# Attention: where VectorE's late additions, join and output additions stand, the split of the maxima, and the place of their transpose

## What was changed

VectorE's odd additions of steps 13 and 15, made after steps 17 and 21, move after step 25, to the other five. The join of the chunk before moves from step 2 to step 0, the inversion from 5 to 4, and TensorE's sums from 4 to 3. The second pair of output additions, both after step 25, is made one at a time, before steps 22 and 24. Three half-wide maxima steps move from the last chunk to the second: 36 and 29 maxima in place of 33 and 32. In the last chunk of a head with maxima, the second value group begins at step 24 with the products 13 to 17, then comes the transpose of the maxima (`TURN` 24, before 22), then the products 18 to 25; ScalarE keeps the transposed row after step 25, as before.

```diff
-EARLY = 7
-MAXES = {"short": (0, [0] * 13), "second": (0, [1, 1, 1, 2] * 6 + [1, 2]), "mid": (T + EARLY, [1] * 26),
-         "last": (5 * T + EARLY, [(j + 1) * 32 // 22 - j * 32 // 22 for j in range(22)] + [0] * 4)}
+EARLY = 10
+MAXES = {"short": (0, [0] * 13), "second": (0, [(j + 1) * 36 // 26 - j * 36 // 26 for j in range(26)]), "mid": (T + EARLY, [1] * 26),
+         "last": (5 * T + EARLY, [(j + 1) * 29 // 22 - j * 29 // 22 for j in range(22)] + [0] * 4)}
 SHORT_AT, WIDE_AT = {6: 0, 12: 7}, {12: 0, 25: 13}
-ODD_AT = {12: [3, 5, 7, 9, 11], 17: [13], 21: [15], 25: [17, 19, 21, 23, 25]}
+ODD_AT = {12: [3, 5, 7, 9, 11], 25: [13, 15, 17, 19, 21, 23, 25]}
+LAST_AT = {12: 0, 24: (13, 17), 25: 18}
...
-TURN = 22
+TURN = 24
...
-            def add(h, c, r):
-
-                dve.wait_ge(inv_done, h * CHUNKS + (c + 2))
-                dve.wait_ge(o_prod, outs(h, c, r) + 2)
-                for q in range(2 * r, 2 * r + 2):
+            def add(h, c, r, part=None):
+
+                if not part:
+                    dve.wait_ge(inv_done, h * CHUNKS + (c + 2))
+                    dve.wait_ge(o_prod, outs(h, c, r) + 2)
+                for q in range(2 * r, 2 * r + 2) if part is None else (2 * r + part,):
...
                     if behind:
-                        if j == 2:
+                        if j == 0:
                             join(*behind)
-                        if j == 5:
+                        if j == 4:
                             invert(*behind)
                         if j == (8 if kind == "short" else 12):
                             add(*behind, 0)
-                        if j == (11 if kind == "short" else 25) and kind != "second":
+                        if kind == "short" and j == 11:
                             add(*behind, 1)
+                        if kind in ("mid", "last") and j in (22, 24):
+                            add(*behind, 1, (j - 22) // 2)
...
-                    if kind == "last" and not final and j == TURN + AHEAD:
+                    if kind == "last" and not final and j == T - 1:
                         keep_top(h + 1)
...
-                    if kind == "last" and not final and j == TURN:
-                        top_turn(h + 1)
                     if behind:
-                        if j == 4:
+                        if j == 3:
                             sums(*behind)
...
-                    group = SHORT_AT if kind == "short" else WIDE_AT
+                    group = SHORT_AT if kind == "short" else LAST_AT if kind == "last" and not final else WIDE_AT
                     if j in group:
                         if group[j] == 0 and kind == "short":
                             pe.wait_ge(v_loaded[b], (h - b) * 8 + 16)
-                        values(kind, g, h, b, c, group[j], j)
+                        if isinstance(group[j], tuple):
+                            values(kind, g, h, b, c, *group[j])
+                        else:
+                            values(kind, g, h, b, c, group[j], j)
+                    if kind == "last" and not final and j == TURN:
+                        top_turn(h + 1)
```

## What the kernel has to compute

```python
q = jnp.concatenate([q_c, _rope(q_r)], axis=-1)
k = jnp.concatenate([k_c, jnp.broadcast_to(_rope(k_r), (b, NUM_HEADS, s, ROPE_HEAD))], axis=-1)
attn = jax.nn.softmax(jnp.einsum('bhqd,bhkd->bhqk', q, k) * scale, axis=-1)
o = jnp.einsum('bhqk,bhkd->bhqd', attn, v).transpose(0, 2, 1, 3).reshape(b, s, NUM_HEADS * UP_HEAD)
x = o @ w_o + residual
```

## Baseline

| | us |
|---|---|
| time before, median of 3 runs (4467.2 to 4473.31) | 4468.38 |
| the profiled execution's own time | 4468.01 |
| its span | 4466.4 |
| TensorE matmuls busy | 3758.4 (84%) |
| VectorE busy | 2625.5 (59%) |
| ScalarE busy | 1672.0 (37%) |
| GpSimd busy | 1129.8 (25%) |

### Its profile

One profiled execution on the slowest core, in us unless ns is written; L12 is line 12 of the kernel. 1 busy time (PEld: TensorE's weight loads), 2 busy tenths in 40 slices (PEclk: granted clock), 3 DMA queues, 4 the chain that ended last, 5 costly groups with the idle time before them and its releaser, 6 DMA issues. The chain is left out here.

```text
span 4466.4 us, 68659 instructions
## 1 busy us (share of the span) xinstructions
PE 3758.4 (84%) x20052; PEld 2774.2 (62%) x20052; DVE 2625.5 (59%) x4544; ACT 1672.0 (37%) x2699; POOL 1129.8 (25%) x1018
## 2 busy tenths in 40 slices
PE   4999557789999999999999999996599995993381
PEld 3888433256666656666666566664499993993371
DVE  4878546577767676776767767534433345444264
ACT  2777323123333433334334343442433332320250
POOL 0000000023333333333333343441133331002315
PEclk8999879679999999999999999997799997995696
DMA  2233037510010101001010010000311112542474
GB/s 101 107 119 110 31 112 253 126 38 4 16 30 5 40 5 40 6 4 40 5 40 6 6 40 5 3 0 1 96 52 56 56 47 95 183 153 95 136 212 117
DMA packets 166159, 289.43 MB, mean 65 GB/s; under 512 B 47155, under 2 KB 143781, under 8 KB 156914
## 3 DMA queue, kind: packets, MB, share of 16 engines
q1 hardware_dynamic: 155148, 256.98, 18.4%
q0 software_dynamic: 10864, 30.67, 2.2%
HBM read 214.88 MB, written 72.97 MB: 64 GB/s over the span
## 5 line engine op out<-in xcount | busy, mean ns | idle before, releaser
L1148 ACT ACTIVATE at_P<-at_S 128x512 f32<-128x512 f32 x1352 | 808.1, 598 | 1005.9 <-PE at_S L1195 881.7
L1038 DVE TENSOR_REDUCE at_part<-at_T 128x512 f32 (+1 forms) x1092 | 737.6, 689 | 437.9 <-PE at_T L1172 431.7
L1023 POOL TENSOR_TENSOR at_even<-at_even,at_P 128x512 f32<-128x512 f32 x568 | 737.6, 1299 | 722.2 <-ACT at_P L1148 703.1
L1210 PE MATMUL at_UR<-at_P,at_V 128*64 128x512 f32 x2496 | 597.3, 596 | 0.0
L1195 PE MATMUL at_S<-at_Qhi,at_Khi 98*128 (+1 forms) x1248 | 523.9, 420 | 1.6 <-ACT at_P L1148 1.6
L1195 PE MATMUL at_S<-at_Qlo,at_Khi 98*128 (+1 forms) x1248 | 488.6, 392 | 0.0
L1195 PE MATMUL at_S<-at_Qhi,at_Klo 98*128 (+1 forms) x1248 | 488.2, 391 | 0.0
L1051 DVE TENSOR_TENSOR at_odd<-at_odd,at_P 128x512 f32<-128x512 f32 x560 | 472.6, 844 | 24.6 <-ACT at_P L1148 7.5
L1172 PE MATMUL at_T<-at_Khi,at_Qhi 98*128 (+1 forms) x1092 | 433.2, 406 | 36.9 <-DVE at_part L1038 36.9
L1020 POOL TENSOR_TENSOR at_even<-at_P 128x512 f32<-128x512 f32 x56 | 71.8, 1282 | 1517.7 <-ACT at_P L1148 1480.1
L1210 PEld LDWEIGHTS at_UR<-at_P,at_V 128*64 128x64 f32 x2496 | 183.2, 137 | 359.8 <-issue 347.7
(11 more groups left out here) (311 smaller groups left out, 6897.8 us busy)
## 6 DMA issues: line engine op xcount, KB each, us to landing
ga_adj<-in_adj_dram SPq DMA_DIRECT2D x26, 1664.0 KB, 6.9
ca_adj<-in_adjT_dram SPq DMA_DIRECT2D x26, 1664.0 KB
ed_rows<-combine SPq DMA_DIRECT2D x52, 512.0 KB, 3.6
es_w<-in_L_ffn_W_dram SPq DMA_DIRECT2D x64, 256.0 KB
qc<-lu_hilo SPq DMA_DIRECT2D x32, 416.0 KB, 3.1
kc<-lu_hilo SPq DMA_DIRECT2D x32, 416.0 KB, 3.2
slots_in<-rt_zero POOLq DMA_DIRECT2D x11, 768.0 KB, 14.0
es_x<-slots_in SPq DMA_DIRECT2D x32, 264.0 KB
```

Of the source, the lines that this page charges most:

```text
L1023: pool.tensor_tensor(even[:, :], even[:, :], Pr[slot_p(kind, j)][:, :], ALU.add).then_inc(even_sum, 1)
L1038: dve.tensor_reduce(part[:, at, n:n + 1].rearrange("p a t -> p (a t)"), Tp[slot][:, :], AX.X, ALU.max).then_inc(top_part, 1)
L1148: act.activation(Pr[slot_p(kind, j)][:, :], Sp[slot_s(kind, j)][:, :], ACT.Exp, scale=SCALE).then_inc(expd, 1)
L1210: done = pe.matmul(Up[half * UP:(half + 1) * UP, :], V[b][:, j, :], Pr[slot_p(kind, j)][:, :], start=(j < 2), stop=(j >= T - 2))
```

## A guess before measuring

TensorE at full clock was taken to bound the attention stage. Saving 59 us from the late additions and 7 from the transpose, less about 8 given back, made net 58 us less: 4,410 us, range 4,385 to 4,442.

## Timing with the edit

Run time went down by 1.6%.

| | before | after |
|---|---|---|
| median, us | 4470.85 (4 runs, 4467.2 to 4482.12) | 4404.24 (4 runs, 4398.72 to 4405.09) |
| span of the profiled execution, us | 4466.4 | 4397.1 |
| TensorE matmuls busy, us | 3758.4 | 3738.3 |
| VectorE busy, us | 2625.5 | 2588.3 |

The ratio is 0.9844, with a 95% interval of 0.9824 to 0.9864: 1.56% faster. The medians lie 66.6 us apart, the two profiled spans 69.3 us. The two other engines' busy times hardly move (ScalarE 1672.8, GpSimd 1124.5). VectorE runs as many instructions as before (4544) and is 37 us less busy: the 560 odd additions of one line of the kernel have become shorter, 844 ns to 723 ns in the mean. Added up, the durations of all VectorE's instructions fall by 63 us; neighbouring ones overlap in the trace, and the busy time counts an overlap once.

The account below looks back on a forecast made before the run.

Parts of the forecast that it names:

- TensorE sets the pace, and the late additions stall it: Attention stage: TensorE bounds; VectorE's odd additions at steps 17 and 21 of wide chunks leave it idle 0.71 and 0.47 us.
- seven additions fit into the value group: Second value group of a wide chunk: seven odd additions need about 5.0 us and fit into its 6.22 us.
- The rival by which they would run at 1.80 us each there too: Second value group: seven additions take 12.6 us, overrun it by 6 us, kernel near 4,660 us; chance of slower 0.04.
- 1.4 us in each of 42 wide chunks, 59 us: Late additions' stalls, six wide chunks in seven heads: 0.71 + 0.47 us and about 0.1 each saved per chunk.
- The transpose inside the group, 7 us: Transpose of the maxima: its wait, 6.3 us in six heads, is covered inside the value group, 7 us over seven.
- 8 us are given back: About 8 us lost: 36 maxima crowd the second chunk; the maxima row has only eight value products to land.

## Review

### Why the prediction was right, and where its terms were off

**The main cause.** The kernel took 4404.24 us after and 4470.85 us before, and the cause of nearly all of it is where VectorE makes the odd additions of steps 13 and 15. With only these two put back after steps 17 and 21, the changed kernel took 4468.98 us (ratio to the kernel before 0.9996, interval 0.9986 to 1.0006); with only these two moved in the kernel before, it took 4413.66 us (0.9872). In a mid chunk, one of four alike among the six wide chunks of a head, the addition at step 17 or 21 starts 0.03 to 0.04 us after one of GpSimd's and takes 1.80 us; in the value group, where GpSimd is idle, it takes 0.72 us. An extra 1.1 us is more than the two buffers of maxima products take up, so TensorE idles before the next maxima product.

**It is the length beside GpSimd, not the place.** A reduction of 0.68 us put at the same two steps of the changed kernel left a mid chunk at 39.31 us and the kernel at 4407.3 us. And in a kernel with both late additions put back, where GpSimd's addition was cut to 0.20 us beside the first, the first took 0.71 us with no stall and the second, beside a full one of 1.28 us, took 1.79 us with a stall of 0.85 us. The page "SBUF — State Buffer" of the Trainium skill, section "Who interferes with whom", has the rule: a VectorE instruction with two SBUF inputs contends with a GpSimd instruction that reads SBUF, and `tensor_reduce` on trn2 never does. The runs agree, with 1.80 against 0.71 us for the addition and 0.68 us for the reduction beside a full GpSimd addition.

**"TensorE sets the pace, and the late additions stall it": right.** So was "seven additions fit into the value group": they took 5.04 us of its 6.22, and the join ended before the next chunk's first maxima product started. The rival by which they would run at 1.80 us each there too, for 4,660 us, did not come: GpSimd was idle for 8.77 us around that group.

**"1.4 us in each of 42 wide chunks, 59 us": the sum came out right by luck.** Moved alone, the late additions took 1.73 us off each mid chunk (164.17 to 157.25 us for four), but 1.15 off the last and 0.53 off the second chunk, 8.6 us a head and 60 us in seven. Two errors cancelled.

The first error is the size of a mid chunk's stall. The prediction took the idle time shown, 0.71 and 0.47 us, and 0.1 for each late product's own length. But where products follow each other without a wait, the recorded end of one lies 0.16 us behind the start of the next, so the idle time shown is that much too short. Counted from start to start, the two late products began 1.10 and 0.87 us after the one before, where 0.23 us is usual, and the instruction behind each began another 0.34 us later, again in place of 0.23: 1.74 us in all.

```profile
1970.38 0.39 PE L1195 MATMUL at_S<-at_Qlo,at_Khi 98*128 x1
...
1971.48 0.50 PE L1172 MATMUL at_T<-at_Khi,at_Qhi 98*128 x1 [0.71 <-DVE at_part L1038]
...
1971.82 1.03 PE L1231 MATMUL at_UR<-at_wo,at_Us 128*128 x4
```

The second error is the count: the prediction took the additions as long in all six wide chunks, and they take 1.80 us in the four mid chunks only. In the second and the last chunk, where some steps have more than one maximum, they meet GpSimd's at other distances. This is, from the kernel before, the later of the late additions of a second chunk, then the earlier one of a last chunk with the stall behind it:

```profile
1270.18 0.68 DVE L1051 TENSOR_TENSOR at_odd<-at_odd,at_P 128x512 f32<-128x512 f32 x1
...
1270.25 1.76 POOL L1023 TENSOR_TENSOR at_even<-at_even,at_P 128x512 f32<-128x512 f32 x1 [1.19 <-ACT at_P L1148]
...
1473.12 1.28 POOL L1023 TENSOR_TENSOR at_even<-at_even,at_P 128x512 f32<-128x512 f32 x1 [0.94 <-ACT at_P L1148]
...
1473.65 1.30 DVE L1051 TENSOR_TENSOR at_odd<-at_odd,at_P 128x512 f32<-128x512 f32 x1
...
1475.61 0.50 PE L1169 MATMUL at_T<-at_Khi,at_Qhi 98*128 98x256 f32 x2 [0.98 <-DVE at_part L1035]
```

In the second chunk VectorE's addition started first, took 0.68 us, and GpSimd's became the long one, with 1.76 us. In the last chunk the first addition took 1.30 us, the other 0.75. So it was in six of the seven heads. In the first head both additions of the second chunk started 0.17 us after GpSimd's and took 1.67 us, and there this chunk took 43.96 us, not 41.87; with the two additions moved alone it took 41.38. The figures that the prediction was built on could have told: of the 29.1 us that TensorE waited idle for maxima from 1200 to 2776 us of the trace, about six heads, 27.1 lie in 23 mid chunks with 1.18 us each, though the prediction took them as agreeing with a stall in every wide chunk.

**"The transpose inside the group, 7 us": right.** With it put back ahead of the group the last chunk took 42.90 us in place of 41.86, 1.04 a head, 7.3 us in seven.

**"8 us are given back" by the maxima crowded into the second chunk and the late row of maxima: wrong in size.** This is the step that made 4,410 of what was 4404. The row cost nothing: the short chunk, whose scores need it, took 17.57 us before and after, and moving the transpose returned its full wait. The three maxima moved made the second chunk about 1.2 us longer and the last about 1.05 us shorter (the difference of the runs with and without the other parts, not a run of its own): about 1 us over seven heads.

**Left out of the sum: 4 us.** The join at step 0 and the output additions one by one took 0.30 us off the second and 0.27 us off the last chunk, and nothing off the mid chunks, whose one maximum a step leaves VectorE 0.22 us idle each time. The ledger of a head is then −8.6 for the late additions, −1.0 for the transpose, −0.6 for join and outputs, and about +0.2 for the maxima, which is the remainder: 10.0 us.

**The parts don't simply add.** With the late additions back, a mid chunk of the changed kernel took 41.44 us, where the kernel before took 41.04: one of its single output additions (0.47 us) stands right behind the later of the late additions, whose stall went from 0.47 to 0.84 us. The last chunk is the other way round: moving the late additions out of it saved 1.15 us in the kernel before, and putting them back into the changed kernel cost 0.28; there the first of them took 0.68 us and no longer 1.30.

### What to carry to other kernels

When TensorE is the limit and waits for VectorE only at some spots, look for the one long instance of an otherwise short operation just ahead of them (692 ns in the median, 1,803 at most), and see what GpSimd does at that moment; the mean of the group, 844 ns, hides it. Count in how many chunks it really is long before multiplying: here in four of six. Move such an operation to a time in which GpSimd is idle and TensorE needs nothing of VectorE; one of 0.68 us can stay where it is, if the buffers hold it. To have VectorE's addition start just before GpSimd's might do as well, as in the second chunk here; no run tried it in a mid chunk. And size a stall by the distance between two markers that recur (here the copies of U, 41.04 and 39.37 us), not by the idle time shown before the matmul.

### What the runs showed of the hardware

- A VectorE addition of two 128x512 SBUF tiles took 0.69 us in the median, and 1.79 to 1.80 us when it started 0.03 to 0.04 us after a GpSimd addition of 1.28 to 1.29 us; it ended 0.55 us after it, and the GpSimd addition was not longer for it. Next to a GpSimd addition of 8 columns (0.20 us) it took 0.71 us.
- In these traces the addition that started second became the long one: where VectorE's addition started 0.07 us before GpSimd's, it took 0.68 us and GpSimd's 1.76; where it started 0.53 us after, it took 1.30.
- A VectorE reduction of a 128x512 tile in SBUF took 674 to 689 ns in all 96 instances; the 59 that ran wholly inside a GpSimd addition took 674 to 677. Here the GpSimd additions weren't longer either.
- A stall is longer than the idle time it shows: two gaps of 0.71 and 0.47 us stood for a mid chunk longer by 1.73 us.
